# Spectral attention and a routed feed-forward on one core: loop bodies of four engines reordered over up to four sequences, inverse transform and row additions in halves, quaternion products in two wide instructions

### What does this kernel compute?

```python
Q = q @ Wq.T + bq; K = mem @ Wk.T + bk; V = mem @ Wv.T + bv
Qf, Kf, Vf = (jnp.fft.fft(z, axis=-2) for z in (Q, K, V))
QK = hamilton(Qf * filt, Kf * filt)
QKV = hamilton(QK, Vf * filt)
x = x + jnp.fft.ifft(QKV, axis=-2).real
...
logits = tokens @ gate_weight.T                 # top 1 of 8 experts
rank = jnp.sum((jnp.cumsum(onehot, 0) - onehot) * onehot, -1)
keep = rank < CAPACITY                          # 1024 rows an expert
h = gelu(einsum('ech,ehi->eci', dispatch, wi)); expert_out = einsum('eci,eih->ech', h, wo)
out = residual + weight[:, None] * expert_out[top1, slot]
```

### What does the change do?

The bodies of all engines are written anew from small pieces. `dft` and the projections are called by unit and half, pieces of up to four sequences stand in one body, six or seven bodies ahead of the loop and five or six behind it are unrolled, and pieces of sequences outside 0..31 are left out by `on(b)`. The inverse is called by half t and by tile; tile 0 waits for the even half of the Hamilton products alone, and `add_attended` is split in `add_even` and `add_odd`. A Hamilton product's eight multiplications of 128x512 become two of 128x2048; the sums stay. The first real row is copied to `real_row` after, not ahead of, the copy that `convert` needs, and signals apart (`real_ev`). The expert stage is unchanged.

```diff
-                        for m, (i, j) in enumerate(((0, 0), (1, 1), (0, 1), (1, 0))):
-                            o = prod[:, m].rearrange("p w (h l e) -> p w h l e", h=2, l=2)
-                            hc.step(v.tensor_tensor(o[:, 0], view(l, i, 0, (3, 0)), view(r, j, 0, (2, 1)), ALU.mult))
-                            hc.step(v.tensor_tensor(o[:, 1], view(l, i, 1, (1, 0)), view(r, j, 2, (-2, 1)), ALU.mult))
+                        every = prod[:].rearrange("p (s m) w n -> p s (m w n)", s=2)
+                        left = bass.AP(lead.tensor, lead.offset, [list(lead.ap[0]), [4 * P, 2], [P, 4], [0, 2], [1, P]])
+                        same = bass.AP(row.tensor, row.offset, [list(row.ap[0]), [4 * P, 2], [0, 2], [1, 4 * P]])
+                        other = bass.AP(row.tensor, row.offset + 4 * P, [list(row.ap[0]), [-4 * P, 2], [0, 2], [1, 4 * P]])
+                        hc.step(v.tensor_tensor(every[:, 0], left, same, ALU.mult))
+                        hc.step(v.tensor_tensor(every[:, 1], left, other, ALU.mult))
...
-                    def inverse(b, t):
-                        if t == 0:
-                            pe.wait_ge(ham, b * HAM + HAM_O)
-                            pe.wait_ge(real_stored, b * 16 + 16)
-                            wait(pe, route, b * ROUTE)
...
+                    def inverse(b, t, tile):
+                        if t == 0 and tile == 0:
+                            pe.wait_ge(ham, b * HAM + HAM_E)
+                            pe.wait_ge(real_stored, b * 16 + 16)
+                            if on(b - 1):
+                                pe.wait_ge(route, (b - 1) * ROUTE + 1)
+                        elif t == 0:
+                            pe.wait_ge(ham, b * HAM + HAM_O)
+                            if on(b - 1):
+                                pe.wait_ge(route, (b - 1) * ROUTE + 12)
+                        else:
+                            pe.wait_ge(unfold, b * UNF + (2 if tile == 0 else 4))
...
-                    def batch(b, p, back, ahead):            # PE
-                        project(b, 3)
-                        if back:
-                            inverse(b - 1, 0)
-                        project(b, 4)
-                        if back:
-                            inverse(b - 1, 1)
-                        project(b, 5)
-                        if ahead:
-                            dft(b + 1, c_fold, cf_ready, 0)
-                            dft(b + 1, q_fold, qf_ready, 4)
-                        router(b - 1, 1 - p, b * 8 + (16 if ahead else 8), back, ahead)
+                    def body(b, p):                          # PE
+                        project(b - 2, 3, 1)
+                        dft(b - 1, 0, 3)
+                        inverse(b - 3, 0, 1)
+                        project(b - 2, 4, 0)
+                        project(b - 2, 4, 1)
+                        project(b - 2, 5, 0)
+                        inverse(b - 3, 1, 0)
+                        project(b - 2, 5, 1)
+                        dft(b - 1, 1, 0)
...
+                        dft(b - 1, 1, 3)
+                        inverse(b - 3, 1, 1)
+                        turn(b - 3, 1 - p, 0)
+                        project(b - 1, 0, 0)
+                        turn(b - 3, 1 - p, 1)
...
+                        project(b - 1, 2, 1)
+                        project(b - 1, 3, 0)
+                        inverse(b - 2, 0, 0)
...
+                    def body(b, p):                          # DVE
+                        folds_c(b)
+                        sums(b - 2, 4)
+                        products(b - 2, 5)
+                        sums(b - 2, 5)
+                        convert(b - 1, 0)
+                        choose(b - 3, 1 - p)
+                        back_to_parts(b - 2, 1)
+                        convert(b - 1, 1)
+                        products(b - 1, 1)
+                        place(b - 3, 1 - p)
+                        convert(b - 1, 2)
+                        sums(b - 1, 1)
+                        products(b - 1, 2)
+                        add_even(b - 2, p, 0)
+                        convert(b - 1, 3)
+                        add_odd(b - 2, p, 0)
+                        folds_q(b)
+                        sums(b - 1, 2)
+                        convert(b - 1, 4)
+                        back_to_parts(b - 1, 0)
+                        products(b - 1, 4)
+                        add_even(b - 2, p, 1)
+                        context_low(b)
+                        add_odd(b - 2, p, 1)
+                        convert(b - 1, 5)
```

More of the change, by code:

```diff
@@ L296, in batch, with real_gather @@
                                      bins_in.rearrange("o (k q e) -> q (o k) e", q=16, e=8)).then_inc(real_loaded, 16)
-                        if ahead:
-                            load_x(b + 2)
-                        if not back:
+                        if isinstance(b, int) and b == 0:
                             clear(1)
+                    def real_gather(b):
+                        if not on(b):
+                            return
                         sp.wait_ge(real_step, b * REAL + REAL)
@@ L347, in _, with body @@
                         sp.dma_start(bias16[:, a], v.rearrange("(c q e) -> q c e", c=4, q=16)).then_inc(consts_in, 16)
-                    load_x(1)
-                    load_c(1)
-                    load_res(0)
+                    sp.dma_start(residual(0), seq(x, 0)).then_inc(res_loaded, 16)
+                    sp.wait_ge(cf_ready, 2)
+                    sp.dma_start(c_in, seq(ctx_in, 1)).then_inc(c_loaded, 16)
+                    sp.wait_ge(qf_ready, 2)
+                    sp.dma_start(x_in, seq(x, 1)).then_inc(x_loaded, 16)
                     sp.wait_ge(setup_v, 1)
                     clear(0)
[L353 to L365, removed]
+                    def body(b):
+                        real_spread(b - 2)
+                        load_x(b)
+                        real_gather(b - 2)
+                        load_c(b)
+                        store(b - 3)
+                        real_store(b - 2)
+                        load_res(b - 2)
+                        real_out(b - 1)
+                    for b in range(6):
+                        body(b)
+                    with sp.Fori(6, 30) as b:
+                        body(b)
+                    for b in range(30, BATCH + 3):
+                        body(b)
                     sp.wait_ge(base_stored, 16 * BATCH)
@@ L371, in _ @@
                 def _(pe):
[L372 to L389, removed]
@@ L391, in project, with dft @@
-                    def project(b, k, slots=(0, 1)):
+                    def dft(b, w, u):
+                        if not on(b):
+                            return
+                        if isinstance(b, int) and b == 0 and w == 0 and u == 0:
+                            pe.wait_ge(fwd_in, 16)
+                        unit = w * 4 + u
+                        folded, ready = ((c_fold, cf_ready), (q_fold, qf_ready))[w]
+                        if u == 0:
+                            pe.wait_ge(ready, b * 2 + 2)
+                        if unit < 2 and on(b - 3):
+                            pe.wait_ge(g_ev, (b - 3) * 4 + 3 + unit)
+                        else:
+                            wait(pe, f1_ev, b * 8 + unit - 1)
+                        ps = xt_ps[u % 2]
+                        for eo in range(2):
+                            for t in range(2):
+                                last = nc.tensor.matmul(ps[:, eo * 256:eo * 256 + 256],
+                                                        folded[:, eo, t, u * P:(u + 1) * P], fwd[:, t, eo, :],
+                                                        start=(t == 0), stop=(t == 1))
+                        last.then_inc(f1_mm, 1)
@@ L427, in turn @@
-                    def turn(b, p, t, f1_done):
+                        if s == 0:
+                            if first and k == 0:
+                                pe.wait_ge(consts_in, 16 * SETUP_DMAS)
+                            if first and k == 1:
+                                gate_sums()
+                                pe.wait_ge(w_split, 2)
+                            if k == 0:
+                                pe.wait_ge(f1_ev, b * 8 + 8)
+                            if k == 1:
+                                pe.wait_ge(c_split, b * 2 + 2)
+                            wait(pe, conv, b * CONV + (k - 1) * 4)
@@ new lines, in project @@
+                        for c in range(CB):
+                            for n, (spec, w) in enumerate(terms):
+                                last = nc.tensor.matmul(pair[k % 2][:, s, :],
+                                                        spec[:, c, tile * 256 + s * P:tile * 256 + (s + 1) * P],
+                                                        w[:, c, :], start=(c == 0 and n == 0),
+                                                        stop=(c == CB - 1 and n == len(terms) - 1))
```

(151 more changed lines are left out.)

477 lines of the change are left out of this document (181 added, 296 removed).

### What did one profiled run look like?

The page is one execution under the profiler, slowest core; times in us unless marked ns, Lnnn a source line. Parts: engine busy times, 40 slices in busy tenths (PEclk is TensorE's granted clock), DMA queues, the critical chain, the costliest instruction groups (busy, mean ns, idle before and its releaser), DMA issues. The chain is left out here.

```text
span 3756.6 us, 49624 instructions
## 1 busy us (share of the span) xinstructions
PE 3512.3 (93%) x15056; PEld 2638.9 (70%) x15056; DVE 2616.5 (70%) x4304; ACT 1529.5 (41%) x2598; POOL 1498.0 (40%) x2985
## 2 busy tenths in 40 slices
PE   6999989989989989989989986999999999999998
PEld 4666656656666666666666664888888888888886
DVE  5889788789788788788888884444444444444443
ACT  4434435435435435435435433333333333333332
POOL 5665665675665666666666641000000000000000
PEclk8999999999999999999999997999999999999999
DMA  5421211211211221211221213333333333333331
GB/s 178 168 86 57 85 51 56 79 57 56 79 52 49 79 68 45 93 65 45 79 68 45 68 35 113 112 101 124 113 114 123 113 124 113 107 107 103 122 101 45
DMA packets 223435, 327.03 MB, mean 87 GB/s; under 512 B 36832, under 2 KB 102624, under 8 KB 223232
## 3 DMA queue, kind: packets, MB, share of 16 engines
q1 hardware_dynamic: 207904, 307.97, 24.0%
q0 software_dynamic: 15360, 16.99, 1.3%
HBM read 256.82 MB, written 101.97 MB: 96 GB/s over the span
## 5 line engine op out<-in xcount | busy, mean ns | idle before, releaser
L1180 POOL TENSOR_TENSOR tally<-tally,unit 1x1 f32<-1x1 f32 x16 | 2.9, 180 | 1357.6 <-DVE mixed L1361 1357.6
L406 PE MATMUL pair<-w_q,q_spec 128*128 128x512 f32 x1024 | 460.5, 598 | 24.1 <-ACT q_spec L576 24.1
L1288 ACT ACTIVATE act<-hid_ps 128x512 f32<-128x512 f32 x256 | 153.1, 598 | 802.4 <-PE hid_ps L1219 802.4
L1349 DVE CAST act_h<-act 128x512 fp32r<-128x512 f32 x256 | 109.4, 427 | 527.9 <-ACT act L1288 527.9
L1219 PE MATMUL hid_ps<-tok_h,w_h 128*128 128x512 f32 x1024 | 405.6, 396 | 3.8 <-DVE tok_l L1337 2.3
L1219 PE MATMUL hid_ps<-tok_l,w_h 128*128 128x512 f32 x1024 | 399.7, 390 | 0.0
L1219 PE MATMUL hid_ps<-tok_h,w_l 128*128 128x512 f32 x1024 | 399.1, 390 | 0.0
L1235 PE MATMUL out_ps<-w_l,act_h 128*128 128x512 f32 x1024 | 398.6, 389 | 0.0
L1233 PE MATMUL out_ps<-w_h,act_h 128*128 128x512 f32 x1024 | 398.3, 389 | 0.0
L1234 PE MATMUL out_ps<-w_h,act_l 128*128 128x512 f32 x1024 | 398.3, 389 | 0.0
L1343 DVE TENSOR_TENSOR w_l<-w_raw,w_h 128x2048 fp32r<-128x2048 f32 x128 | 293.4, 2293 | 90.8 <-ACT w_h L1282 90.8
(11 more groups left out here) (177 smaller groups left out, 8469.2 us busy)
## 6 DMA issues: line engine op xcount, KB each, us to landing
w_raw<-in_L_ffn_wi SPq DMA_DIRECT2D x128, 512.0 KB, 3.5
w_raw<-in_L_ffn_wo SPq DMA_DIRECT2D x128, 512.0 KB, 4.7
w_raw<-in_x SPq DMA_DIRECT2D x32, 1024.0 KB, 5.2
w_raw<-in_ctx SPq DMA_DIRECT2D x32, 1024.0 KB, 7.1
x_res<-in_x SPq DMA_DIRECT2D x31, 1024.0 KB, 5.3
out<-x_res SPq DMA_DIRECT2D x31, 1024.0 KB, 4.3
slots<-rows SPq DMA_DIRECT2D x4, 4160.0 KB, 20.7
got<-slots SPq DMA_DIRECT2D x16, 1040.0 KB, 7.2
```

The source lines that it names most:

```text
L406: last = nc.tensor.matmul(pair[k % 2][:, s, :], spec[:, c, tile * 256 + s * P:tile * 256 + (s + 1) * P], w[:, c, :], start=(c == 0 and n = ...
L1288: nc.scalar.activation(act32[i % 2][:], hid_ps[i % 2][:], ACT.Gelu).then_inc(gelu, 1)
L1349: v.tensor_copy(act_h[i % 4][:], act32[i % 2][:]).then_inc(ah_ready, 1)
```

### How fast was the old version?

| what | value |
|---|---|
| time, median of 3 runs | 3754.94 us (3754.02 to 3754.99) |
| the profiled execution: its time, and the span of its trace | 3758.4 us, 3756.6 us |
| PE busy, share of the span | 3512.3 us, 93% |
| DVE busy, share of the span | 2616.5 us, 70% |
| window 1000 to 1400 us (loop over sequences): PE, DVE, ACT, POOL busy | 367.64, 340.23, 175.97, 262.61 us |
| the same window: granted clock of PE | 0.97 of full speed |
| window 2400 to 3700 us (experts): PE busy, granted clock | 1298.54 us, 1.00 |
| window 2270 to 2360 us (between the stages): PE busy, granted clock | 61.69 us, 0.79 |

### Faster or slower?

Change in run time: -4.7%.

The new kernel takes 3579.03 us (median of 4 runs, 3577.07 to 3580.65) against 3754.97 us before: a ratio of 0.953, 95% interval 0.9514 to 0.9547, or 176 us less.

A forecast was written before the change was run, and what follows sets the result against it. PE bounds the loop: removing 7.2 us of idle and slow clock leaves about 61 us, with 1.5 us given back 62.7 us a sequence. Saving 5.6 us over some 30 sequences, 168 us, gives 3587 us, range 3545 to 3655.

The forecast's parts named there:

- 5.5 us a sequence idle: PE's idle time in the loop, mostly the even_ps wait of about 4.2 us, plus 0.8 us for the last spectrum.
- 1.7 us by the lower clock: After PE's long wait the same four matmuls take 3.57 us against 1.88 us, the engine at its lower clock.
- a floor near 61 us a sequence: PE's loop time once nearly all of 7.2 us is removed, from about 68.3 us a sequence.
- the distance between the inverse's two halves: On PE, about three projection halves between the first even inverse and the second, so awaited pieces are done several us ahead.
- work between the last spectrum and the first projection: Other PE work put there, where a wait for the last spectrum had added 0.8 us a sequence.
- The step that failed: On DVE, 32 narrow multiplications become 8 wide, gaining nearer 3 us; little room is left, so 1.5 us is given back.
- a give-back of 1.5 us: Allowance per sequence for DVE's 55 us of work and chained waits below 61 us, giving 62.7 us.
- The size: Over some 30 steady-state sequences, 5.6 us each make 168 us; filling, draining and the expert stage stay unchanged.
- The way to the other side: DVE's fixed order makes PE wait for converted pairs at several places; 69 us a sequence, near 3775 us; slower: 0.07.

### Why was the prediction right, and in one step for the wrong reason?

It forecast 3587 us (3545 to 3655); 3579 us were measured.

**What bounds the loop.** The prediction said that PE's work is the bound and that PE lost 5.5 us a sequence idle and 1.7 us by the lower clock after the long wait for the row additions, 7.2 us in all, to a floor near 61 us. That held closely. With the whole change but the wide multiplications (each product done by eight narrow ones again) a sequence took 60.7 us where it had taken 68.0, PE was busy for 400 of 400 us at full clock, and the kernel took 3534.5 us.

**The main cause of the gain** is the new order of the engines' instruction lists: with everything but the wide multiplications the kernel is 223 us faster (3534.5 against 3757.0 us in the same session), more than the 176 us of the whole change. In the old order the lists formed a ring. PE waited 4.2 us a sequence for the row additions on DVE, and DVE in turn stood idle for 4.2 us at the router's logits, which PE makes, and 2.7 us at a pair that ScalarE copies:

```profile
1088.66 0.19 DVE L996 TENSOR_TENSOR logit<-even_ps,rows 128x32 f32<-128x32 f32 x1 [4.24 <-PE even_ps L444]
...
1092.89 0.42 DVE L908 TENSOR_TENSOR s<-re,pair 128x256 f32<-128x256 f32 x1 [2.69 <-ACT re L593]
```

These rows are of DVE's timeline in the kernel before; between 1024.20 and 1083.01 us, the time in which PE waited, DVE has no wait. The view of DVE's waits from 400 to 2000 us has the logits in the old kernel with 96.3 us in 23 times. In the new kernel they hold DVE for 7.1 us in 16 times, and the one who ends that is GpSimd:

```profile
DVE q_fold L871 <- ACT w_raw L615: 67.4, 26, 2.6
...
DVE logit L1031 <- POOL rows L782: 7.1, 16, 0.4
```

The new DVE list puts the previous sequence's last product and sums where it used to idle, and the sums that PE doesn't need behind the conversions and additions that it does. One list alone doesn't do it. With one move in DVE's list the old kernel gained 38 us and PE waited at the next conversion. With two it lost 17 us and PE waited behind ScalarE's list. With moves in DVE's, ScalarE's and GpSimd's lists it gained 67 us and PE waited behind GpSimd. Which smallest set of moves would bring the whole gain stays open: PE's own list was never reordered alone, and no run takes out the later copy of the first real row with its own signals.

**The finer waits of the inverse.** The prediction counted on the distance between the inverse's two halves and on work between the last spectrum and the first projection. The distance is what the order gives. The split by tiles adds nothing beside the wide multiplications: with the tiles put together again the new kernel took 3579.2 us.

**The step that failed** is the one on the wide multiplications. It said that they relieve DVE by about 3 us a sequence, and that DVE, with little room left, costs 1.5 us of the gain; GpSimd had no term in it. Measured, the relief was 1.7 us (4 x 0.42: two wide ones take 4.42 us of DVE where eight narrow ones take 4.84), and it was not needed: with narrow ones DVE was busy for 384.54 of 400 us and PE never waited for it. The loss that was booked on DVE exists, 1.3 us a sequence, but the wide multiplications themselves make it, by way of GpSimd. With them alone the old kernel got 63 us slower, and without them the new one got 45 us faster. With the wide multiplications in, but nine of the ten steps of the chaotic map left out of GpSimd's work, the new kernel took 3531.6 us, and PE was busy for 400 of 400 us. The chain can be followed in ScalarE's waits from 400 to 2000 us, in the new kernel

```profile
ACT w_raw L615 <- POOL q_bias L759: 161.9, 25, 6.9
ACT x_res L658 <- POOL rows L782: 116.2, 25, 4.9
```

and in the new one with narrow multiplications:

```profile
ACT w_raw L615 <- POOL q_bias L759: 47.0, 25, 2.7
ACT x_res L658 <- POOL rows L782: 38.4, 26, 3.2
```

ScalarE waits 6.5 instead of 1.9 us each time for the scales (`q_bias`), its list slips, and PE waits for the token blocks behind it, 20.8 us in 1600. With the map steps left out the wait for `q_bias` is no longer in this view, and PE has no wait. The wait for the token blocks is 0.8 us a sequence; the lower clock after such waits (0.99 against 1.00) is left for the rest of the 1.3 us. The old kernel shows the same path: with the wide multiplications put in, ScalarE's wait for a mean from GpSimd went from 26.3 to 127.0 us in 1600, and PE waited 40.8 us for the token blocks where it had not waited for them. Two estimates, a give-back of 1.5 us and a true one of 1.3 us, are alike by luck; the mechanism was another.

**The size.** The forecast took 5.6 us from each of 30 sequences, 168 us. It was 5.96 us in each of 31, 184.8 us, less 4.2 us of later filling and small differences at the ends.

**The way to the other side**, PE waiting for converted pairs at several places instead of for one thing, did not come in the new kernel. With the one move in the old kernel's DVE list it did come: PE waited for such pairs 36 times, 67.0 us between 400 and 2000 us, where it had been 4.3 us.

### What carries over to other kernels?

When several engines run in-order lists around one that sets the pace, a wait on that engine belongs to the ring of lists, not to the instruction that ends it. Before moving one piece, look at where the engine that is waited for stood idle itself, and check every piece behind the moved one, on the other engines too. Merging short DVE instructions into long ones on operands in SBUF was not free here, with a long chain of small instructions on GpSimd beside them: compare what DVE gains with what GpSimd's chain loses, and where that chain is waited for.

### What did the runs show of the hardware that was not expected?

In these traces a long DVE instruction with two SBUF inputs holds up a small GpSimd instruction until it ends itself. GpSimd and, below, DVE in the new kernel:

```profile
1046.72 2.36 POOL L817 TENSOR_TENSOR real_t<-real_t 16x64 f32<-16x64 f32 x1
1049.16 2.25 POOL L818 TENSOR_TENSOR real_p<-real_v,real_t 16x64 f32<-16x64 f32 x1
```

```profile
1046.61 2.29 DVE L956 TENSOR_TENSOR prod<-s,s 128x2048 f32<-128x2048 f32 x1
1048.83 2.40 DVE L957 TENSOR_TENSOR prod<-s,s 128x2048 f32<-128x2048 f32 x1
```

Each of the two GpSimd instructions ends 0.2 us after a multiplication of DVE ends (1049.08 and 1048.90, 1051.41 and 1051.23). The last step of this chain, L818 writing `real_p`, takes 2248 ns on average from 400 to 2000 us in the new kernel, and never less than 2245:

```profile
L818 POOL TENSOR_TENSOR real_p<-real_v,real_t 16x64 f32<-16x64 f32 x25 | 56.2, 2248 | 2.0
```

and with narrow multiplications 494 ns, at most 650:

```profile
L818 POOL TENSOR_TENSOR real_p<-real_v,real_t 16x64 f32<-16x64 f32 x26 | 12.8, 494 | 2.0
```

How that slows a chain is seen best in the small 128x4 steps of the chaotic map and of the scales behind it, many of which take 0.20 us when no long multiplication runs beside them (as at 1031.18 us in the new kernel). With narrow multiplications one step gets through beside each: eight steps start between 1007.65 and 1011.99 us, while the eight multiplications of a product run, and take 0.52 to 0.65 us each. With wide ones only two get through in a product, as the steps at 1026.63 and 1028.83 us in the new kernel, which take 2.12 us each. Other long DVE instructions do the same: under a fold of two 128x1024 instructions the 16x64 steps took 1.36 and 1.18 us in the kernel with narrow multiplications. The Trainium skill, in SBUF — State Buffer, section Who interferes with whom, states that a DVE instruction with two SBUF inputs contends with a GpSimd instruction that reads SBUF, and in section SBUF: two separate sides that whichever starts first gets the port for the whole instruction while the other fully blocks. The traces here agree, by the 2.25 us that a GpSimd step takes under a 2.40 us multiplication. The section Who interferes with whom also says that the order of issue decides who blocks. Here GpSimd was lengthened most, and the DVE multiplication beside it took 2.40 us where others take 2.28 us.

The second thing was in the forecast's sum already, and the runs bear it out: the clock adds to a wait. After a single wait of 3.33 us in the kernel before, and of 3.78 us in the one with two moves in DVE's list, the matmuls behind it took 1.7 us longer (3.57 for 1.88 us, 5.35 for 3.61 us). In the kernel before, PE had been busy without a gap from 1030.00 to 1044.00 us, at a granted clock of 1.00, the level of 2.4 GHz. Behind the wait the granted clock was 0.50, the level of 1.2 GHz, from 1047.70 to 1050.80 us, and 1.00 again from 1051.20 to 1058.00 us. In the two kernels in which PE never waited between 1000 and 1400 us the granted clock was 1.00 in that window.
